# Overlapped batches in a graph layer, and masked tau x moved from VectorE to ScalarE in a tridiagonalisation

**Profile.** How to read it: one execution, slowest core, us unless ns; L and a number is a source line. 1 busy time by engine, 2 the same in 40 slices (tenths; PEclk the granted TensorE clock), 3 DMA queues, 4 the chain that set the end, 5 groups by cost and what they waited for, 6 DMA issues and landing times. The chain is left out here.

```text
span 5606.4 us, 77880 instructions
## 1 busy us (share of the span) xinstructions
PE 3828.7 (68%) x20140; PEld 1854.1 (33%) x20140; DVE 3820.5 (68%) x17681; ACT 2109.2 (38%) x8031; POOL 1435.0 (26%) x4913
## 2 busy tenths in 40 slices
PE   7889888888888888888889242232100054699999
PEld 4445444444433333333333110010000032244444
DVE  7787777877766666666665888888888733244444
ACT  3455545554444444444443556666200000012111
POOL 0777777777777730000000000000000000000000
PEclk9999999999988888776675676666555576799999
DMA  0000000000000000000000000000000100000000
GB/s 9 2 2 1 2 1 1 1 1 1 1 1 1 1 1 1 1 1 1 1 1 1 0 0 0 0 0 0 0 0 0 49 0 0 0 4 6 7 6 8
DMA packets 17622, 16.28 MB, mean 3 GB/s; under 512 B 1880, under 2 KB 14560, under 8 KB 17248
## 3 DMA queue, kind: packets, MB, share of 16 engines
q1 hardware_dynamic: 17248, 12.02, 0.8%
HBM read 7.83 MB, written 4.19 MB: 2 GB/s over the span
## 5 line engine op out<-in xcount | busy, mean ns | idle before, releaser
L282 PE MATMUL h_trailing<-h_zeros 128*128 128x512 bf16 x4118 | 1325.6, 441 | 0.0
L282 PEld LDWEIGHTS h_trailing<-h_zeros 128*128 128x128 bf16 x4118 | 467.3, 136 | 233.9 <-issue 86.2
L327 PE MATMUL h_prow<-A,h_vp 128*32 128x256 f32 (+1 forms) x4336 | 487.1, 396 | 65.9 <-DVE h_vp L566 54.3
L839 PE MATMUL ev_pairs<-ev_sgn,ev_ident_bf 128*128 128x480 bf16 x256 | 125.2, 489 | 539.5 <-ACT ev_sgn L806 539.5
L1529 PE MATMUL ffn_pE<-fWd,ffn_hT 128*128 128x512 f32 x1024 | 479.2, 629 | 0.0
L350 PE MATMUL h_dve_bank<-h_sel,h_rows 128*128 128x1 f32 x2552 | 399.8, 254 | 4.7 <-ACT h_rows L402 4.6
L365 ACT ACTIVATE t_b<-h_dve_bank,h_sc 128x1 f32<-128x1 f32 x511 | 133.5, 261 | 687.1 <-DVE h_sc L564 687.1
L689 POOL TENSOR_TENSOR leaf_qi<-leaf_q,leaf_minus 1x2 f32<-1x2 f32 x540 | 375.8, 696 | 42.3
L350 PEld LDWEIGHTS h_dve_bank<-h_sel,h_rows 128*128 128x128 f32 x2552 | 365.9, 201 | 23.4 <-issue 10.0
L872 DVE SCALAR_TENSOR_TENSOR ev_H<-ev_H,ev_ne2s,ev_t 128x120 f32<-128x120 f32 x992 | 340.9, 344 | 35.4
L402 ACT COPY h_rows<-h_prow 128x256 f32<-128x256 f32 (+3 forms) x766 | 252.1, 329 | 253.2 <-PE h_prow L327 248.8
(11 more groups left out here) (493 smaller groups left out, 7611.1 us busy)
## 6 DMA issues: line engine op xcount, KB each, us to landing
out_y<-X SPq DMA_DIRECT2D x16, 256.0 KB, 2.3
fWd<-in_L_ffn_Wd SPq DMA_DIRECT2D x8, 256.0 KB
A<-in_adj SPq DMA_DIRECT2D x1, 1024.0 KB, 5.3
fW<-in_L_ffn_W SPq DMA_DIRECT2D x1, 256.0 KB
gW<-in_L_gnn_W SPq DMA_DIRECT2D x2, 64.0 KB
X<-in_x SPq DMA_DIRECT2D x4, 0.5 KB, 9.6
gb<-in_L_gnn_b SPq DMA_DIRECT2D x1, 64.0 KB
gb<-in_L_gnn_b SPq DMA_DIRECT2D x1, 0.5 KB
```

The source lines that it names most:

```text
L282: nc.tensor.matmul(spare[:, 0:n], zeros[:, 0:P], zeros[:, 0:n], start=True, stop=True)
L327: last = mm(prow[32 * i:32 * i + 32, part, lo:hi], x[:, w0 + i, :], A[:, w0 + i, lo:hi], start=True, stop=True)
```

**Old kernel.**

| what | value |
| --- | --- |
| time, median of three runs (lowest, highest) | 5592.15 us (5562.67, 5597.13) |
| profiled execution: its time, its span | 5608.14 us, 5606.4 us |
| busy share of the span: PE, DVE, ACT, POOL | 68%, 68%, 38%, 26% |
| mean granted TensorE clock over the span | 0.797 |
| graph layer, batch loop: from its first operation to its last | 4592.66 to 4863.88 us |
| closing products, 128 matmuls of 512 columns: first and last start | 4864.0 and 4918.6 us |
| expert layer: from there to the end | 4926 to 5606 us |

**Computes.**

```python
def gnn(features, A, W1, b1, W2, b2):
    deg = jnp.sum(A, axis=0) + jnp.sum(A, axis=1) - jnp.diagonal(A)
    d_inv_sqrt = jnp.where(deg > 0, jax.lax.rsqrt(deg), 0.0)
    L = jnp.diag(deg) - A
    L_norm = d_inv_sqrt[:, None] * L * d_inv_sqrt[None, :]
    _, U = jnp.linalg.eigh(L_norm)
    agg = jnp.einsum('mn,bnd->bmd', U.T, features)
    h = jax.nn.relu(agg @ W1 + b1)
    out = h @ W2 + b2
    return jnp.einsum('nm,bmd->bnd', U, out)

def ffn(x, W1, b1, Wg, bg, Wd, bd):
    xf = x.reshape(-1, 128)
    H = jax.nn.gelu(xf @ W1 + b1, approximate=False)
    probs = jax.nn.softmax(H @ Wg + bg, axis=-1)
    assign = jnp.argmax(probs, axis=-1)
    out = jnp.zeros_like(xf)
    for e in range(8):
        y = H @ Wd[e] + bd[e]
        out = out + jnp.where((assign == e)[:, None], probs[:, e:e + 1] * y, 0.0)
    return out.reshape(x.shape)

x = x + gnn(_layernorm(x), adj, ...)
x = x + ffn(_layernorm(x), ...)
```

**Patch.** In each column ScalarE now forms es before its copy of pcol, c0 behind that copy, and, once VectorE has written a_col, the product sa, then a masked tau, tau x of the blocks (`xtm`) and c1; the store of the previous v comes last. VectorE no longer forms `xtm`, and waits for ScalarE's just ahead of the next x. In the graph layer the loops are unrolled and TensorE works on the first product of batch t, the hidden product of t - 1 and the second product of t - 2 in turn, with two or three buffers of each kind; VectorE normalises the next batch ahead and adds the bias three batches late. The closing products go by quarters of the batches first, and each quarter waits only for its own batches.

```diff
--- before.py
+++ after.py
@@ -239,8 +239,8 @@
         half_ident = M.sb("half_ident", [P, P])
         guard = M.sb("guard", [P, 1])
         zeros = M.sb("zeros", [P, N], mybir.dt.bfloat16)
-        sc = M.sb("sc", [P, 9])
-        sg, root, rcp, tw, op, c0, c1, es, hh = (sc[:, i:i + 1] for i in range(9))
+        sc = M.sb("sc", [P, 10])
+        sg, root, rcp, tw, op, c0, c1, es, hh, masked_tau = (sc[:, i:i + 1] for i in range(10))
         a_col = ya[:, 1, :]
         trailing = M.ps("trailing", [P, NC - 1, N])
         prow = M.ps("prow", [P, 2, N])
@@ -254,7 +254,7 @@
         spare = trailing[:, NC - 2, :]
         names = ("dve_order", "act_order", "setup", "first_entry", "first_sum", "first_stored", "x_ready", "norm_in",
                  "norm_ready", "root_ready", "scalars_ready", "rows_ready", "rows_copied", "zrow_ready",
-                 "zrow_copied", "z_ready", "pcol_ready", "pcol_copied", "a_col_ready", "a_pivot_in", "dots_in", "dots_ready", "dots_read", "dots_taken", "w_ready",
+                 "zrow_copied", "z_ready", "pcol_ready", "pcol_copied", "xtm_ready", "a_col_ready", "a_pivot_in", "dots_in", "dots_ready", "dots_read", "dots_taken", "w_ready",
                  "transposed", "transposes_copied", "updates_ready", "A_updated", "leaf_order")
         S = {n: M.sem(n) for n in names}
         block = ctx.enter_context(nc.Block())
@@ -408,18 +408,25 @@
                     act.wait_ge(S["zrow_ready"], z_before[k] + 1)
                     o.settle()
                     copy(zr[0:32 * W, 0, 0:n], zrow[len(parts) - 1][0:32 * W, 0:n]).then_inc(S["zrow_copied"], 1)
-                    if W <= 2:
-                        act.wait_ge(S["pcol_ready"], k + 1)
-                        copy(C[:, 0, w0:NC, 0], pcol[:, w0:NC]).then_inc(S["pcol_copied"], 1)
+                act.wait_ge(S["scalars_ready"], k + 1)
+                o.plain(line(es, half_ident[:, p:p + 1], ACT.Identity, scale=G.s_b[:, k:k + 1]))
+                if n and W <= 2:
+                    act.wait_ge(S["pcol_ready"], k + 1)
+                    copy(C[:, 0, w0:NC, 0], pcol[:, w0:NC]).then_inc(S["pcol_copied"], 1)
+                o.plain(line(c0, G.tau_b[:, k:k + 1], ACT.Identity, scale=0.5))
+                o.settle()
+                act.wait_ge(S["a_col_ready"], k + 1)
+                line(sa[:, 1:2], a_col[:, w0:w0 + 1], ACT.Identity, scale=es).then_inc(S["a_pivot_in"], 1)
+                x = vp[:, k % 2, :, 0]
+                o.then(line(masked_tau, below[:, p, 0:1], ACT.Identity, scale=G.tau_b[:, k:k + 1]))
+                if W > 1:
+                    o.plain(line(xtm[:, w0 + 1:NC], x[:, w0 + 1:NC], ACT.Identity, scale=G.tau_b[:, k:k + 1]))
+                o.then(line(xtm[:, w0:w0 + 1], x[:, w0:w0 + 1], ACT.Identity, scale=masked_tau))
+                act.sem_inc(S["xtm_ready"], 1)
+                o.plain(line(c1, G.tau_b[:, k:k + 1], ACT.Identity, scale=G.s_b[:, k:k + 1]))
                 if k:
                     v_stored(k - 1)
-                act.wait_ge(S["scalars_ready"], k + 1)
-                o.plain(line(c0, G.tau_b[:, k:k + 1], ACT.Identity, scale=0.5))
-                o.plain(line(es, half_ident[:, p:p + 1], ACT.Identity, scale=G.s_b[:, k:k + 1]))
-                o.plain(line(c1, G.tau_b[:, k:k + 1], ACT.Identity, scale=G.s_b[:, k:k + 1]))
-                act.wait_ge(S["a_col_ready"], k + 1)
                 o.settle()
-                line(sa[:, 1:2], a_col[:, w0:w0 + 1], ACT.Identity, scale=es).then_inc(S["a_pivot_in"], 1)
             scalars_of_w(COLUMNS - 1)
             v_stored(COLUMNS - 1)
 
@@ -559,10 +566,11 @@
                     w1, _, p1 = shape_of(k + 1)
                     nudged = rym[:, w1:w1 + 1]
                     o.plain(stt(nudged, ident[:, p1:p1 + 1], -NUDGE, nudged, ALU.mult, ALU.add))
-                o.then(stt(xtm[:, blocks], x, tau, below[:, p, 0:W], ALU.mult, ALU.mult))
+                o.settle()
                 dve.wait_ge(S["dots_ready"], k + 1)
                 ts(op, pd[:, 0:1], r, pd[:, 1:2], ALU.mult, ALU.add).then_inc(S["dots_read"], 1)
                 dve.wait_ge(S["dots_read"], k + 1)
+                dve.wait_ge(S["xtm_ready"], k + 1)
                 stt(x_next, xtm[:, blocks], op, rym[:, blocks], ALU.mult, ALU.subtract).then_inc(S["x_ready"], 1)
                 dve.wait_ge(S["x_ready"], k + 2)
             o.settle()
@@ -1377,16 +1385,17 @@
 
def graph_layer(nc, G):
 
     with ExitStack() as ctx:
         M = Mem(nc, ctx, "gnn_")
         v, X = nc.vector, G.X
-        f = M.sb("f", [P, NC, D])
+        f = M.sb("f", [P, 3, NC, D])
         sq = M.sb("sq", [P, NC, D])
         st = M.sb("st", [P, 5, NC])
-        aT = M.sb("aT", [P, N])
-        hT = M.sb("hT", [P, N])
+        aT = M.sb("aT", [P, 2, N])
+        hT = M.sb("hT", [P, 2, N])
         O = M.sb("O", [P, NC, B, D])
-        pagg, ph, po = M.ps("pagg", [P, N]), M.ps("ph", [P, N]), M.ps("po", [P, NC, D])
+        pagg, ph, po = M.ps("pagg", [P, 2, N]), M.ps("ph", [P, 2, N]), M.ps("po", [P, 2, NC, D])
         py = M.ps("py", [P, 2, N])
         order_s, root_in, rooted = M.sem("order"), M.sem("root_in"), M.sem("rooted")
         f_s, agg_s, a_s, h_s, hr_s, o_s, of_s = (M.sem(n) for n in
@@ -1395,23 +1404,37 @@
         block = ctx.enter_context(nc.Block())
         GB = N // D
 
+        def at_least(engine, sem, count):
+            if count > 0:
+                engine.wait_ge(sem, count)
+
         @block.tensor
         def _(pe):
-            with pe.Fori(0, B) as t:
-                pe.wait_ge(f_s, t + 1)
+            for t in range(B + 2):
+                if t < B:
+                    pe.wait_ge(f_s, t + 1)
+                    at_least(pe, a_s, t - 1)
+                    for c in range(NC):
+                        last = nc.tensor.matmul(pagg[:, t % 2, :], f[:, t % 3, c, :], G.U[:, c, :],
+                                                start=(c == 0), stop=(c == NC - 1))
+                    last.then_inc(agg_s, 1)
+                if 0 <= t - 1 < B:
+                    u = t - 1
+                    pe.wait_ge(a_s, u + 1)
+                    at_least(pe, hr_s, u - 1)
+                    nc.tensor.matmul(ph[:, u % 2, :], G.gW1[:], aT[:, u % 2, :], start=True, stop=True).then_inc(h_s, 1)
+                if t >= 2:
+                    u = t - 2
+                    pe.wait_ge(hr_s, u + 1)
+                    at_least(pe, of_s, u - 1)
+                    for g in range(NC):
+                        last = nc.tensor.matmul(po[:, u % 2, g, :], hT[:, u % 2, g * P:(g + 1) * P], G.gW2[:],
+                                                start=True, stop=True)
+                    last.then_inc(o_s, 1)
+            i = 0
+            for q in range(B // GB):
+                pe.wait_ge(of_s, (q + 1) * GB)
                 for c in range(NC):
-                    last = nc.tensor.matmul(pagg[:], f[:, c, :], G.U[:, c, :], start=(c == 0), stop=(c == NC - 1))
-                last.then_inc(agg_s, 1)
-                pe.wait_ge(a_s, t + 1)
-                nc.tensor.matmul(ph[:], G.gW1[:], aT[:], start=True, stop=True).then_inc(h_s, 1)
-                pe.wait_ge(hr_s, t + 1)
-                for g in range(NC):
-                    last = nc.tensor.matmul(po[:, g, :], hT[:, g * P:(g + 1) * P], G.gW2[:], start=True, stop=True)
-                last.then_inc(o_s, 1)
-            pe.wait_ge(of_s, B)
-            i = 0
-            for c in range(NC):
-                for q in range(B // GB):
                     if i >= 2:
                         pe.wait_ge(yf_s, i - 1)
                     for g in range(NC):
@@ -1423,32 +1446,55 @@
 
         @block.scalar
         def _(act):
-            with act.Fori(0, B) as t:
-                act.wait_ge(root_in, t + 1)
-                nc.scalar.activation(st[:, 2, :], st[:, 1, :], ACT.Sqrt).then_inc(rooted, 1)
-                act.wait_ge(agg_s, t + 1)
-                nc.scalar.copy(aT[:], pagg[:]).then_inc(a_s, 1)
-                act.wait_ge(h_s, t + 1)
-                nc.scalar.activation(hT[:], ph[:], ACT.Relu, bias=G.gb1[:]).then_inc(hr_s, 1)
+            act.wait_ge(root_in, 1)
+            nc.scalar.activation(st[:, 2, :], st[:, 1, :], ACT.Sqrt).then_inc(rooted, 1)
+            for t in range(B + 1):
+                if t + 1 < B:
+                    act.wait_ge(root_in, t + 2)
+                    nc.scalar.activation(st[:, 2, :], st[:, 1, :], ACT.Sqrt).then_inc(rooted, 1)
+                if t < B:
+                    act.wait_ge(agg_s, t + 1)
+                    at_least(act, h_s, t - 1)
+                    nc.scalar.copy(aT[:, t % 2, :], pagg[:, t % 2, :]).then_inc(a_s, 1)
+                if t >= 1:
+                    u = t - 1
+                    act.wait_ge(h_s, u + 1)
+                    at_least(act, o_s, u - 1)
+                    nc.scalar.activation(hT[:, u % 2, :], ph[:, u % 2, :], ACT.Relu, bias=G.gb1[:]).then_inc(hr_s, 1)
 
         @block.vector
         def _(dve):
             dve.wait_ge(G.x_loaded, 16 * NC)
```

(39 more changed lines are left out.)

**Predicted.** Chains of short dependent steps were taken to bound both changed stages, with VectorE bounding the overlapped graph loop. From 5592 us, 160 us (graph layer) and 85 us (tridiagonalisation) came off, giving 5347 us, range 5270 to 5430.

**After the run.** Faster: a run takes 6.9% less time than it did.

The kernel takes 5192.14 us (median of four runs, 5183.18 to 5212.6) against 5583.27 us for the kernel before on the same chip: ratio 0.9307, 95% interval 0.9265 to 0.935. The profiled execution, the longest of the four, has a span of 5210.8 us and a mean granted clock of 0.845 (before: 5606.4 us, 0.797).

A forecast was written before the change was run, and what follows sets the result against it.

The forecast's parts named there:

- fixed tax: Tridiagonalisation columns at 1.2 GHz: filler matmuls hold the dots back and take some of the saving, leaving 85 of 100 us.
- The chain itself: Tridiagonalisation, 511 columns: shorter chains of dependent steps save 65 us plus about 35 us, of which 85 us is counted.
- Taking the masked tau x from VectorE: Every tridiagonalisation column: with it moved away, VectorE's read of the dots starts about 0.13 us sooner, 65 us in all.
- The new order of ScalarE's operations: Last 256 columns: with c1 moved back, ScalarE's pivot product waits less, 0.1 to 0.2 us each, about 35 us.
- The feared case: Every column: new ScalarE operations finish behind VectorE's need, adding 0.3 us, 150 us in all; slower overall given 0.02.
- The first half of the columns: Tridiagonalisation's first 255 columns: some 33 us saved, from VectorE's read of the dots starting about 0.13 us sooner.
- The graph layer: Batch loop: three batches in flight, VectorE bounding at about 6.1 us each, 106 us in place of 271, about 160 saved.
- over 80% busy, a share at which the early columns were granted over 0.9: Overlapped graph loop: TensorE needs about 5.3 us at 2.4 GHz of each 6.1 us batch, so its clock should be high.
- as the mean grant is 0.70: Graph layer before the change: reading that two thirds of TensorE's aggregation runs at 1.2 GHz in a 17.07 us batch.

**Why the prediction was wrong: the clock was taken as given.**

**The main cause.** The kernel became 391 us faster where 245 us were forecast, and the excess is TensorE's clock in the last 256 columns of the reduction. The prediction summed shortened steps and treated the share of time at 1.2 GHz as a fixed tax on them: where the clock is at 1.2 GHz, it said, "the filler matmuls hold the dots back instead and take some of it", and it took 15 of 100 us off for that. That step failed, in sign too: the clock had to be entered as a gain of some 150 us. In these columns the granted clock itself depends on how TensorE's work and pauses lie within a column, and the change moved the share of time at 2.4 GHz from 0.68 to 0.97 (W = 2) and from 0.41 to 0.84 (W = 1). Before the change a column costs 5.57 us at 2.4 GHz and 7.70 us at 1.2 GHz with W = 2, and 5.30 and 6.92 us with W = 1.

The tax as such is real. In the median column wholly at 1.2 GHz the filler leaves TensorE no pause ahead of the dots, and with W = 1 such a column takes 6.82 us after in place of 6.92 us, 0.10 us less where it is 0.37 us less at 2.4 GHz. What failed is that the number of such columns was held fixed.

**The size, split.** With every column at 2.4 GHz the kernel before would need 128 x 5.57 + 127 x 5.30 = 1386 us for the last 255 columns, and the kernel after 128 x 5.25 + 127 x 4.93 = 1298 us: the chain gives 88 us. The measured times are 1600 and 1360 us. The part above those sums is 214 us before and 62 us after. Some 20 us of each are the longer columns at a panel's ends, as that much is left in the kernel before with more filler, where 0.995 of the time is at 2.4 GHz; the rest is time at 1.2 GHz. It fell by 152 us. That this equals the traces' excess over the forecast (397 for 245 us) is in part luck: the first 255 columns gave 47 us less than forecast, and the chain of the last, the graph layer and the tax that wasn't due gave 20, 11 and 15 us more.

**What shows it.** With 768 more columns of zeros multiplied in each of the last 256 columns, and no step of the chain changed, the kernel before became 175 us faster, 5414 us, with a grant of 1.00 in those columns. With 768 fewer, the kernel after went back to 5571 us, its chain as short as ever. A column's useful work is the same in both pairs; only TensorE's filler, and with it its idle time, differs.

**What the clock goes by** is less plain. Medians of the columns that lie wholly at 2.4 GHz, W = 2, then W = 1 ("pause" is TensorE's wait ahead of the dots):

| kernel | column, us | TensorE busy | pause, us | share of all time at 2.4 GHz |
| --- | --- | --- | --- | --- |
| before | 5.57, 5.30 | 79%, 74% | 0.63, 0.63 | 0.68, 0.41 |
| before, 768 more of zeros | 5.55, 5.29 | 85%, 80% | 0.30, 0.30 | 0.995, 0.995 |
| masked tau x on ScalarE alone | 5.44, 5.17 | 81%, 76% | 0.63, 0.63 | 0.70, 0.65 |
| ScalarE's new order alone | 5.38, 5.07 | 81%, 77% | 0.46, 0.40 | 0.96, 0.93 |
| after | 5.25, 4.93 | 83%, 79% | 0.45, 0.39 | 0.97, 0.84 |
| after, 768 fewer of zeros | 5.07, 4.96 | 79%, 72% | 0.66, 0.73 | 0.27, 0.10 |

The busy share doesn't tell the clock: 81% goes with 0.70 and with 0.96, and 79% with 0.68 and with 0.27. In these six kernels the clock is high where the pause ahead of the dots is 0.46 us or less and low where it is 0.63 us or more, but no run changed that pause and left the busy share as it was. With 768 fewer columns of zeros the clock falls as often as before the change where W is 2 (61 times in either trace), but stays down 10.9 us on average in place of 4.2 us; in its columns at 1.2 GHz TensorE still pauses 0.26 us ahead of the dots, where before it doesn't pause at all. And after's 0.84 with W = 1 rests on three falls, one of 78 us, so it can't be told from the 0.93 of the new order alone.

No long wait is needed for a fall: TensorE's longest pause in these columns before is 0.92 us. The Trainium skill, "TensorE: Matmul & The Clock Gate", section "A second HAM failure mode: psum-queue depth-cycling", tells of a kernel in which frequent short idling between groups of matmuls made the clock swing between its two levels. The traces agree: the record before swings among 0.5 and 1.0 only, with 853 us of the reduction's columns at 0.5, against 358 us after.

**The chain itself** was read rightly, with sizes near. Forecast was 100 us at full clock, 85 us counted. The columns at 2.4 GHz became shorter by 0.14, 0.02, 0.32 and 0.37 us for W = 4, 3, 2 and 1, which sums to 108 us over the columns. Taking the masked tau x from VectorE gives 0.13 us where it was tried alone (W of 2 or less), 0.13 us forecast. The new order of ScalarE's operations gives 0.19 and 0.23 us with W = 2 and 1; 0.1 to 0.2 us was forecast. The feared case, that ScalarE's product comes later than VectorE needs it, didn't come: it is ready at least 0.47 us ahead in every column, and about 0.5 us to spare was forecast.

**The first half of the columns** was forecast to give some 33 us and gave none: 1450 us before, 1464 us after. Three traces of the same reduction as before have 1442 to 1459 us at a share of 0.89 to 0.92 at 2.4 GHz, and the two of after's have 1464 and 1465 us at 0.84, so the loss is small but repeats. One reason is seen in the steps: with W = 3 or 4 sa starts 0.10 us after the reduction's end in place of 0.03 to 0.04 us; why the new order costs this was not tried. The other is the lower share. With the order alone it was 0.85 and these columns were 33 us slower; with the masked tau x moved alone it was 0.93, hardly above that spread, and they were 36 us faster, about the 33 us of the step. Why the grant falls there, with TensorE already 89 to 94% busy in a column at 2.4 GHz, stays open.

**The graph layer** came as forecast: 171 us for 160. VectorE bounds the overlapped loop, at 5.87 us a batch (6.1 forecast), TensorE is busy 85.10 of 91 us at a grant of 1.00, and the loop takes 100 us (106 forecast). Here the rise of the clock was foreseen, though by a loose argument: that TensorE would be "over 80% busy, a share at which the early columns were granted over 0.9". Those columns had it busy 87% (the first 900 us), and the columns from 1800 to 2700 us had it busy 84% at a grant of 0.78. The reading that two thirds of the aggregation ran at 1.2 GHz, "as the mean grant is 0.70", was also too low: 0.70 says that 60% of the loop's time was at 1.2 GHz, and the record of the grant has 5.58 of the aggregation's 6.46 us there. The overlapped graph layer alone made the kernel 5419 us. Filler in the serial loop, which only holds the clock, is worth 42 us of the 171.

**The parts add up** nearly. Against the kernel before on the same chip, the new order alone gives 179 us, the masked tau x alone 79 us and the graph layer alone 154 us, 412 in all for the measured 391 us; each is uncertain by some 30 us or more. The order of a few 0.2 us operations on ScalarE looked by its steps like the smallest part (35 us forecast) and is worth about as much as the whole graph layer: its steps at 2.4 GHz are 53 us, and the rest goes with the clock.

**What to carry to other kernels.**

- Where TensorE waits inside a short repeated step, treat its clock as a result of the change, to be summed beside the steps. Look at one step at 2.4 GHz before and after, at its length with the same TensorE work and at each pause. Here the clock was worth 152 us and the shorter steps 88 us in the same columns.
- Test that before tuning the chain: 768 columns of zeros more in a step showed in one run what the clock could give, 175 us. Don't judge by the busy share of a mixed stretch, as a slow clock makes TensorE look busier (88% at a grant of 0.59 here, 82% at 0.95). Nor does the share at 2.4 GHz settle it: 79% went with 0.68 and with 0.27 of the time at 2.4 GHz.

**What the runs showed of the hardware.**

- Taking 768 filler columns of zeros (0.32 us at 2.4 GHz, by the 0.21 us that a filler matmul of 512 columns adds to a group) out of a 5 us column of the reduction dropped the grant over the last 256 columns from 0.95 to 0.59 and cost 379 us.
- In before's serial graph layer the grant repeated with the loop: about 10.2 us at 1.2 GHz and 6.8 us at 2.4 GHz in each 17.07 us batch, with most of the aggregation in the slow part. With six filler products a batch the grant was 1.00, and a batch took about 14.3 us.
